# Other steps for the norms, the copies, the key parts, the masks, the expert loads and the list gather of a two-layer attention and expert kernel

## The edit

All of it moves work to other steps or other engines. In turn -1 the second part of batch 0's key split goes from GpSimd to VectorE, and the query stack waits for the query's parts alone. GpSimd runs one small `pow` ahead of its first use. The second layer's masks are made in four pieces at four steps of turn 0, not in one at step 1. The second key split of the first layer comes at step 12 rather than 7; the inverse deviation at 13 rather than 8. ScalarE reads finished `misc` banks ahead of the step's square. The output projection, the finish, the second norm and the rows come one or two steps later. The expert weights are issued at step 29 of turn 8 instead of 9, behind the stack of the second layer's batch 1, and the list is read back at step 24 of turn 9 instead of 18.

```diff
--- before.py
+++ after.py
@@ -82 +82 @@
 ATTEND_AT = (3, 5, 7, 8)
 XN_AT, QK_AT, GATE_AT, UP_AT, DOWN_AT = 0, (2, 4, 19, 23), (7, 24, 27), (13, 26, 33), 36
 SMALL_AT, TURN_SMALL_AT, COMBINE_AT = (6, 8, 14, 16, 18), 27, 27
-V1_AT, OT1_AT, S1_AT, XN2_AT, LG_AT = 9, 15, 17, 29, 35
-PART1_AT, REST_AT, PARTS23_AT = (3, 5, 20, 24), (4, 6, 21, 25), (5, 7, 22, 26)
-STATS_AT, RSTD_AT, NORM_AT = 7, 8, 23
-FINISH_AT, STATS2_AT, RSTD2_AT, RMS_AT, NORM2_AT, ROWS_AT, WRITE_ROWS_AT = 18, 19, 20, 21, 25, 32, 36
+V1_AT, OT1_AT, S1_AT, XN2_AT, LG_AT = 9, 15, 18, 30, 35
+PART1_AT, REST_AT, PARTS23_AT = (3, 5, 20, 24), (4, 6, 21, 25), (5, 12, 22, 26)
+STATS_AT, RSTD_AT, NORM_AT = 7, 13, 23
+FINISH_AT, STATS2_AT, RSTD2_AT, RMS_AT, NORM2_AT, ROWS_AT, WRITE_ROWS_AT = 19, 20, 21, 22, 27, 33, 36
+MASKS_AT = (16, 21, 27, 31)
 
 LOGIT_STEPS, EXP_AT, CUM_AT = (36, 37, 38, 39), 1, 2
 CHOICE_STEPS, RANK_AT, PLACE_AT = (0, 1, 11, 12, 13, 14, 15, 16), 10, (14, 16, 18, 21)
@@ -154 +155 @@
 
 EARLY = 2
 Q_AT, V_AT = (5, 7, 9), 13
-SUM_AT, PART1B_AT, SPLIT_AT, STACK_AT = (8, 10), (9, 11), (11, 16), 17
+SUM_AT, PART1B_AT, SPLIT_AT, STACK_AT = (10, 11), (11, 12), (12, 21), 17
 LATE_Q_AT, LATE_SUM_AT, LATE_STACK_AT = (16, 18, 21), (24, 25), 3
 LATE_PART1B_AT, LATE_SPLIT_AT = {False: (26, 27), True: (34, 35)}, {False: (26, 29), True: (34, 36)}
 O_LAST_AT, OT_AT, S_AT, SCALE_S_AT = 6, 9, 12, 15
 FIRST_TILE, LAST_TILE = STEPS + 2, STEPS * (B - 1) - 4
-TABLE_AT, LISTS_AT, FLOAT_AT, TURN_LISTS_AT, FETCH_FROM = 14, 18, 26, 27, 30
+TABLE_AT, LISTS_AT, FLOAT_AT, TURN_LISTS_AT, FETCH_FROM = 14, 24, 29, 30, 30
 GATHER, TX, TH, PRE, TANH, TM, TY, TADD, SEND, WEIGHTS = -12, 0, 3, 4, 5, 7, 9, 10, 14, 12
 Y_AT, Y_TANH_AT = 11, 17
 
@@ -479 +480 @@
         w2_sem = sem("w2_in")
         ident_done = sem("ident_done")
         half_done = sem("half_done")
+        pow_ready = sem("pow_ready")
         v_ones1_done = sem("v_ones1_done")
         nobody_done = sem("nobody_done")
         cum_zero = sem("cum_zero")
@@ -654 +656 @@
 
             def stack_first_queries():
 
-
-                wait_for(sp, part3_done, 0, 1)
+                wait_for(sp, part3_done, 0, 0)
                 for half in range(2):
                     for r, part in enumerate(Q_PART):
                         sp.dma_start(q_stack1[FD * r:FD * r + FD, 4 * half:4 * half + 4, :],
@@ -711 +712 @@
                     fill()
                 if batch(t - 1) and step == WRITE_ROWS_AT:
                     write_rows(t - 1)
-                if t == B and step == 9:
+                if t == B and step == STACK_AT + 12:
                     load_experts()
 
             def stack(b, n):
@@ -1231 +1232 @@
                 nc.scalar.activation(expd[:], shifted[:], ACT.Exp).then_inc(exp_logits_done.sem, 1)
 
             def first_step(t, step):
+                take_results(t, step)
                 if batch(t):
                     square(t, step)
+
+            def take_results(t, step):
                 if batch(t - 2) and step == EXP_AT:
                     exp_logits(t - 2)
                 if batch(t + 1):
@@ -1359 +1363 @@
                 i, g = QK[k]
                 wait_for(dve, part1_done, b, k)
                 if b > 0:
-                    wait_for(dve, part3_done, b - 1, k)
+                    wait_for(dve, part3_done, b - 1, max(k, 1))
                 nc.vector.tensor_tensor(rest[:, i, g], misc_bank_of("qk", b, k), parts[:, i, 0, g], ALU.subtract)\
                     .then_inc(rest_done.sem, 1)
+
+            def split_first_keys():
+
+                wait_for(dve, rest_done, 0, 1)
+                wait_for(dve, part2_done, 0, 0)
+                nc.vector.tensor_copy(parts[:, 1, 1, 0], rest[:, 1, 0]).then_inc(part2_done.sem, 1)
+                wait_for(dve, part2_done, 0, 1)
+                wait_for(dve, part3_done, 0, 0)
+                nc.vector.tensor_tensor(parts[:, 1, 2, 0], rest[:, 1, 0], parts[:, 1, 1, 0], ALU.subtract)\
+                    .then_inc(part3_done.sem, 1)
 
             def ffn_weights():
                 dve.wait_ge(w_sem, 5 * 16)
@@ -1591 +1605 @@
                 if batch(t + 1):
                     if step in REST_AT:
                         rest_of(t + 1, REST_AT.index(step))
+                    if t == -1 and step == REST_AT[1]:
+                        split_first_keys()
                 if batch(t):
                     if step - 2 in GATE_AT:
                         gated(t, GATE_AT.index(step - 2))
@@ -1879 +1895 @@
                     wait_for(pool, rms_step, b, n - 1)
                 if n == 0:
                     wait_for(pool, rstd2_step, b, 1)
+                    if b == 0:
+                        pool.wait_ge(pow_ready, 2)
                     if b > 0:
                         wait_for(pool, choice, b - 1, 0)
                         wait_for(pool, rows_done, b - 1, NB - 1)
@@ -1912 +1930 @@
                 g.indirect_dma_start(token_list, bass.IndirectOffsetOnAxis(ap=pos[:, n:n + 1], axis=0),
                                      token[:, n:n + 1], None).then_inc(listed, 16)
 
-            def second_masks():
+            def second_masks(n):
...
+                if n == 0:
+                    g.memset(mask[:], 0.0).then_inc(masks_done, 1)
+                    g.memset(ident_b[:], 0.0).then_inc(masks_done, 1)
+                if n < 2:
+                    rows = slice(64 * n, 64 * n + 64)
...
+                elif n == 2:
+                    wait_for(pool, part3_done, 1, 3)
+                    for tile_row in range(2):
...
+                else:
...
             def first_step(t, step):
                 if step % SLOTS == 0:
@@ -1946 +1972 @@
                         mask_squares(b, c, 1)
                 if step % SLOTS == 5 and batch(t):
                     mask_squares(t, step // SLOTS, 0)
-                if step in PARTS23_AT and batch(t + 1):
+                if step in PARTS23_AT and batch(t + 1) and (t, step) != (-1, PARTS23_AT[1]):
                     parts23(t + 1, PARTS23_AT.index(step))
                 if step == RSTD_AT and batch(t + 2):
                     inverse_std(t + 2)
@@ -1961 +1987 @@
                     place(NB * (t - 2) + at.index(step))
                 if t == 1 and step == 3:
                     before_select()
-                if t == 0 and step == 1:
-                    second_masks()
+                if t == 0 and step in MASKS_AT:
+                    second_masks(MASKS_AT.index(step))
 
             def second_consts(n):
 
@@ -2091 +2117 @@
             g.affine_select(out=ident[:], in_=ident[:], compare_op=ALU.not_equal, fill=1.0, base=0,
                             pattern=[[-1, P]], channel_multiplier=1).then_inc(ident_done, 1)
             pool.wait_ge(half_done, 1)
+            g.memset(rms[:, 0], 1.0).then_inc(pow_ready, 1)
+            pool.wait_ge(pow_ready, 1)
+            g.tensor_tensor(rms[:, 1], rms[:, 0], minus_half[:, 0:NB], ALU.pow).then_inc(pow_ready, 1)
             inverse_std(0)
             for turn in ALL_TURNS:
                 for t1, t2, step in steps_of_turn(turn):
```

More of the change, by code:

```diff
@@ L1913, in place @@
                                      token[:, n:n + 1], None).then_inc(listed, 16)
-            def second_masks():
[L1920 to L1924, removed]
+            def second_masks(n):
[4 more added lines that the diff above has]
+                    rows = slice(64 * n, 64 * n + 64)
+                    pool.wait_ge(masks_done, 2 + 4 * n)
+                    if n == 1:
+                        wait_for(pool, masked1, 0, 11)
                     for half in range(2):
@@ L1930, in second_masks @@
                             .then_inc(masks_done, 1)
[L1931 to L1940, removed]
+                    pool.wait_ge(masks_done, 6 + 4 * n)
+                elif n == 2:
+                    wait_for(pool, part3_done, 1, 3)
+                    for tile_row in range(2):
+                        rows = slice(64 * tile_row, 64 * tile_row + 64)
+                        pool.wait_ge(masks_done, 10 + 3 * tile_row)
+                        for view, fill in ((mask[rows, 1], BIG), (ident_b[rows, 1, 0:64], 1.0),
+                                           (ident_b[rows, 1, 64:P], 0.0)):
+                            g.affine_select(out=view, in_=view, compare_op=ALU.is_ge, fill=fill, base=62,
+                                            pattern=[[0, 64]], channel_multiplier=-1).then_inc(masks_done, 1)
+                    pool.wait_ge(masks_done, 16)
+                else:
+                    g.iota(number[:], [[1, TILES]], base=0, channel_multiplier=0, allow_small_or_imprecise_dtypes=True)\
+                        .then_inc(masks_done, 1)
+                    g.iota(token[:], [[P, B * NB]], base=0, channel_multiplier=1).then_inc(masks_done, 1)
             def first_step(t, step):
```

## What the kernel has to compute

```python
x = L0_attn_hidden_states                       # 8 x 512 x 128, FP32
xn = _layernorm(x)
s = _L0_attn_ref(xn, Wq, Wk, Wv, Wo)            # 16 heads: ((q k^T)^2 * mask) v over its row sums
g = _silu(_L0_ffn_ref(xn, w_gate, w_up, w_down))  # silu(x wg) * (x wu), times wd, hidden 384
x = x + s * g
xn = _layernorm(x)
s = _L1_attn_ref(xn, Wqa, Wqb, Wkva, Wkvb, Wout, bout)  # low rank, rope, causal softmax, 4 key heads
g = _silu(_L1_ffn_ref(xn, rms_w, gate_w, W1, b1, W2, b2))  # top 1 of 8 experts, hidden 512
return x + s * g
```

## Where the time went without the edit

| what | value |
|---|---|
| time, median of 3 | 849.25 us (849.05 to 849.56) |
| the profiled execution's own time | 848.03 us |
| its span | 846.3 us |
| PE busy | 738.6 us (87%) |
| DVE busy | 558.2 us (66%) |
| ACT busy | 455.0 us (54%) |
| POOL busy | 485.0 us (57%) |
| PE busy, 90 to 340 us (turns 1 to 6, roughly) | 46.0 to 47.3 us of each 50 |
| PE busy and granted clock, 390 to 440 us | 40.05 of 50 us, 0.71 |
| PE busy and granted clock, 440 to 490 us | 41.26 of 50 us, 0.74 |
| granted clock of the whole | 0.937 |

### Profiler output for the unedited kernel

How to read it: one execution, slowest core, us unless ns; L and a number is a source line. 1 busy time by engine, 2 the same in 40 slices (tenths; PEclk the granted TensorE clock), 3 DMA queues, 4 the chain that set the end, 5 groups by cost and what they waited for, 6 DMA issues and landing times.

```text
span 846.3 us, 16251 instructions
## 1 busy us (share of the span) xinstructions
PE 738.6 (87%) x5562; PEld 373.2 (44%) x5562; DVE 558.2 (66%) x1372; ACT 455.0 (54%) x919; POOL 485.0 (57%) x717
## 2 busy tenths in 40 slices
PE   3589999899999999889788799999899999899975
PEld 1224344444444444334343255555545555455422
DVE  4334746455554544446896688979888798788664
ACT  1456666566666666552033465556465564555683
POOL 3644637375756565763744656758567585355453
PEclk9789999999999999999757799999999999999975
DMA  3996757566856666621913232342432424312051
GB/s 85 123 143 71 90 75 72 89 78 89 87 80 75 77 77 87 81 42 54 219 32 49 92 50 106 109 119 89 118 126 91 130 73 118 132 71 98 35 150 50
DMA packets 73490, 76.83 MB, mean 91 GB/s; under 512 B 10473, under 2 KB 66146, under 8 KB 73408
## 3 DMA queue, kind: packets, MB, share of 16 engines
q1 hardware_dynamic: 68896, 70.75, 43.9%
q0 software_dynamic: 3552, 4.24, 2.0%
q10 hardware_dynamic: 960, 0.79, 0.8%
HBM read 13.37 MB, written 6.92 MB: 24 GB/s over the span
## 4 chain that ended last, share of the span: by engine, by line
PE 27%; SPq 10%; DVE 7%; POOL 7%; issue 5%; ACT 3%; DMA 3%; POOLq 0%; DVEq 0%; ACTq 0%
SPq L730 6%; PE ring_mr_pv L1077 6%; DVE ffn_stack L1663 3%; PE misc L1126 3%; PE misc L1118 3%; PE ring_mr_pv L1036 3%; PE av_er L1058 3%; POOL q_stack_probs L2018 2%; ACT q_stack_probs L1286 2%; SPq L632 2%; DMA token_list<-token,pos 1%; PE av_er L838 1%; SPq L738 1%; PE misc L1003 1%; PE misc L1086 1%
## 5 line engine op out<-in xcount | busy, mean ns | idle before, releaser
L1175 ACT ACTIVATE squares_experts<-ring_mr_pv 128x512 f32<-128x512 f32 x320 | 183.0, 604 | 138.9 <-PE ring_mr_pv L822 137.9
L1286 ACT ACTIVATE q_stack_probs<-av_er 128x512 f32<-128x512 f32 x320 | 174.1, 596 | 136.6 <-PE av_er L1058 136.1
L1663 DVE TENSOR_REDUCE ffn_stack<-ring_mr_pv 128x1 f32<-128x512 f32 (+3 forms) x352 | 205.6, 631 | 11.3 <-PE ring_mr_pv L1036 8.9
L1867 POOL TENSOR_SCALAR_AFFINE_SELECT squares_experts<-squares_experts 128x640 f32<-128x640 f32 (+2 forms) x192 | 86.9, 482 | 121.4 <-ACT squares_experts L1175 121.2
L2018 POOL TENSOR_SCALAR_AFFINE_SELECT q_stack_probs<-q_stack_probs 128x512 f32<-128x512 f32 x128 | 82.5, 666 | 88.8 <-ACT q_stack_probs L1286 88.3
L822 PE MATMUL ring_mr_pv<-q_stack_probs,k_stack_tiles 96*128 96x512 bf16 (+3 forms) x512 | 109.8, 305 | 4.5 <-DVE prep_project L1363 4.5
L838 PE MATMUL av_er<-squares_experts,v_ones_stack 128*32 128x512 f32 (+3 forms) x1024 | 97.3, 452 | 7.9 <-POOL squares_experts L1867 7.9
L1032 PE MATMUL ring_mr_pv<-mask,ident_b 64*128 64x64 bf16 (+2 forms) x704 | 87.1, 212 | 9.2 <-DVE ffn_stack L1663 8.5
L822 PEld LDWEIGHTS ring_mr_pv<-q_stack_probs,k_stack_tiles 96*128 96x128 bf16 x512 | 45.4, 101 | 78.6 <-issue 40.9
L2060 POOL DMA_INDIRECT expert_out<-sg_tile_out,gate_route x39 | 42.4, 1088 | 24.3 <-DVE sg_tile_out L1718 17.6
L879 PE MATMUL misc<-xnT_tanh,ffn_stack 128*128 128x512 f32 x96 | 54.3, 648 | 1.5 <-DVE ffn_stack L1381 1.2
(11 more groups left out here) (221 smaller groups left out, 1394.3 us busy)
## 6 DMA issues: line engine op xcount, KB each, us to landing
k_stack_tiles<-squares_experts SPq DMA_DIRECT2D x39, 578.0 KB, 3.2
q_stack_probs<-parts_rows SPq DMA_DIRECT2D x90, 128.0 KB
k_stack_tiles<-parts_rows SPq DMA_DIRECT2D x90, 128.0 KB
prep_project<-prep_project SPq DMA_DIRECT2D x36, 64.0 KB
ffn_stack<-prep_project SPq DMA_DIRECT2D x36, 64.0 KB
x_all<-L_attn_hidden_states SPq DMA_DIRECT2D x8, 256.0 KB, 8.0
rows<-sg_tile_out SPq DMA_DIRECT2D x8, 256.0 KB, 2.3
squares_experts<-L_ffn_W SPq DMA_DIRECT2D x1, 2048.0 KB, 7.8
```

What stands on the lines that cost most here:

```text
L1175: nc.scalar.activation(squares[:, c % 2, slot], ring[:, n % RING], ACT.Square)\
L1286: nc.scalar.activation(probs[:, u % 2, group_at(n)].rearrange("p h q -> p (h q)"), er[:, n % ER], ACT.Exp, scale=EXP_SCALE).then_inc(exp_d ...
L1663: nc.vector.tensor_reduce(maxima[:, i, h0:h0 + heads], mr[:, (MB * b + n) % MR, 0:heads * keys].rearrange("p (h k) -> p h k", h=heads), AX ...
L1867: g.affine_select(out=view, in_=view, compare_op=ALU.is_ge, fill=0.0, base=0, pattern=pattern, channel_multiplier=-1).then_inc(masked1.sem, 1)
```

## A guess before measuring

The prediction took TensorE, busy 47.3 of 50 us, to bound the first layer's full turns. Terms 2 + 5 + 3 + 1 = 11 us, less 2, gave 849.25 - 9 = 840 us, range 832 to 847 us.

## Measured

The edit saved 2.8% of the run time.

The changed kernel takes 825.27 us (823.33 to 826.22, four runs) where the kernel before takes 849.15 us beside it. The ratio is 0.9721, with a 95% interval of 0.9697 to 0.9744: 23.7 us faster, outside the predicted range of 832 to 847 us. Slow executions, more than 1.5% above the fastest of the same kernel, are left out of the ratios; there were only two, both of the kernel with the join put back, whose ratio so rests on the other two of its four.

What follows compares the result with a forecast made beforehand.

Steps and rivals of the forecast that it cites:

- the first layer's rounds: First layer's full turns: reading result banks earlier was to win 2 us over the eight turns.
- the join: Where the two layers meet: 5 us from issuing the stack before expert loads, 3 us from reading the token list later.
- the start: Turn -1: VectorE splitting the keys' last part in parallel lets the key stack issue earlier, 1 us.
- 2 taken off: 2 us deducted for expert weights colliding with later stacks and for the later list coming nearer to the first tiles.
- the four moves counted on: Earlier bank reads 2 us, stack before expert loads 5, later list read 3, key split on VectorE 1.
- only part of the other 2.7 us: First layer's full turns: TensorE busy 47.3 of 50 us, so reordering could win back only part of the rest.
- off that path: First layer's turns: steps moved by one or two were held not to lie on TensorE's bounding path; no gain counted.
- the loads: Where the layers meet: stack ahead of expert loads takes about 13 us of issue off the chain; 5 us gain.
- the gap: Before the kernel change, 445 to 450 us: VectorE and TensorE run dry; removing this and a little more counted 5 us.
- The list: Second layer's token list, read six steps later so GpSimd's masks go first: 3 us gain.
- the way to the other side: Later expert issue delays SyncE, a gap reappears in turn 9, squares behind reads stall TensorE: 854 us; chance of slower 0.10.

Runs made afterwards that it cites:

- the join put back: Changed kernel with expert loads, list gather, its conversion and turn, and the second layer's early sums and splits at their old steps; ratio 0.9734, about 826.6 us.

## Afterwards

### Why the prediction was right in direction and wrong in size

The prediction said 840.0 us, range 832 to 847 us, with 2 us from the first layer's rounds, 8 from the join, 1 from the start and 2 taken off. Measured were 825.27 us. The direction was right; the sizes were not, and two of the four moves counted on gave next to nothing.

**Main cause.** Most of the 23.7 us, about 19, come from two orders of instructions in the first layer's turns. ScalarE reads a finished result bank before it takes the step's square, so that TensorE finds the bank free; with that alone the kernel before took 0.9838 of its time (13.8 us less; 8.9 us by the trace's span), and put back alone in the changed kernel it cost 13.2 us (0.9876 less 0.9721), of which the trace bears out 10 to 12. And GpSimd masks the squares before it does the second key split and the inverse deviation; put back alone, that cost 4.4 us in time (0.9773) and 7.8 us by the trace's span (831.1 against 823.3 us). Both together on the kernel before gave 19.2 us (0.9774, interval 14 to 25 us). Of the rest, about 2 us are the earlier first scores at the start, and round 7 gained 4.5 us in all, most of it by the second layer's later splits.

**The first layer's rounds: 2 us forecast, 13.5 measured in rounds 1 to 6.** This is the step that failed most. The prediction took TensorE's 47.3 us of busy time in 50 for a floor, of which "only part of the other 2.7 us" could come back, and called the steps that move by one or two "off that path"; GpSimd's second split and deviation, moved by five steps, got no term at all and are worth 1.1 us a round. Per round of 43.8 us TensorE was busy for 40.74 us and stood for 3.06 us; after the change it was busy for 40.11 us of 41.74 and stood for 1.63 us. So the trace held a bound of 3 us a round, 18 us in six, and the sum used 2 us in eight. Each wait in the list is 0.2 to 0.9 us long and looks like nothing, but every round has them all. Also, the busy time itself fell by 0.6 us with the same 295 matmuls at full clock, so a part of the "busy" was standing too. The Trainium skill says in "Perfetto Trace Analysis", section "Tensor Engine Instruction (MATMUL, LD_WEIGHTS)", that the profiler estimates the end of such an instruction and does not observe it; the 40.74 and 40.11 us for the same matmuls agree.

**The start: 1 us forecast, 7.8 measured.** The mechanism was right: VectorE's key split has the key stack issued 1.2 us sooner and the first scores 2.3 us sooner. What was left out is the turn behind it. GpSimd's second split and deviation stood ahead of the first masks there; with those two put back in the changed kernel the first down projection came at 66.0 us instead of 61.8, 4.3 us: 2.2 us of waiting for masks, and 6.8 us at half clock with it. The reads ahead of the squares give another 0.8 us (68.8 against 69.5 us with that edit alone).

**The join: 5 us forecast for the loads, -1.0 measured.** The prediction read the chain rightly up to the stack: the expert loads stood ahead of it, and the engines ran dry behind it. The step that failed is that this issue was all that held the stack, and that the gap would close with it. First, the next in SyncE's queue were maxima rows that VectorE had yet to make: with the loads moved and the second layer's early splits at their old steps, SyncE stood 7.3 us for them, the stack's last copy came 1.5 us sooner than before (49.3 us after the last down projection, not 50.9) and the join was 1.5 us shorter (70.8 us, not 72.3). Second, the same change moved GpSimd's split of batch 1's keys later; VectorE waits 5.1 us for it ahead of those maxima, the last copy lands after 52.3 us and the join takes 73.3 us, 2.5 more. Third, the gap lies behind the stack: 18.87 us from the last copy to the mask that ends it, before and after, most of it GpSimd's work, and VectorE is busy for 1.05 us of five as it was for 1.01. The old steps have a risk of their own, which moving the loads takes away: in four traces the maxima rows issued right behind the loads took from 3.0 to 7.6 us, and the join from 71.4 to 76.8 us with them. The times (0.9738 with the early splits back, 0.9734 with the loads and the list back as well) are too coarse to show it.

**The list: 3 us forecast, at most 0.6 measured.** The wait of GpSimd shrank from 12.0 to 2.5 us as foreseen. That others would gain by it is what failed: 40 exponentials into the second layer the changed kernel is 0.6 us ahead of the kernel before, and 0.1 us ahead of the changed kernel with loads, list and early splits put back.

**Round 7: not forecast, 4.5 us measured.** The early splits of the second layer's batch 0 fall into it. With their old steps back alone, GpSimd keeps TensorE waiting for 4.3 us at once, with a stretch at half clock, and the round takes 48.8 us. Net of what the join loses by them, about 1.5 us remain.

**What was taken off: 2 us for collisions, and the way to the other side.** No collision of the expert weights with a stack shows in the waits. The gap in turn 9 stayed, as the other side had it, but not for its reason: the chain into the gap does not go over SyncE's later loads. Squares stalled TensorE nowhere: putting results first made the rounds shorter, because a square still waited 7 to 8 us a round for its scores, time in which the result could be read.

### What to carry to other kernels

A bottleneck engine that is busy 93% of a steady stretch still has 7%, and in a kernel that repeats the stretch eight times this is a larger sum than any gap that one sees in the timeline; list its waits for one repetition, add them up however small, and multiply. Where an engine that works in order has both a result that is already there and an input that is still being made, the result goes first; and work that nobody waits for goes behind the one that the bottleneck waits for. When moves at a join are judged, follow the chain to the next in-order queue: taking 13 us of issue out of SyncE's way gained 1.5 us, because the next item in its queue was not ready either. And a wait of 2 us in front of TensorE can cost 4, when its clock falls.

### What the runs showed of the hardware

TensorE's clock has two levels in these traces, full (2.4 GHz) and half (1.2 GHz). With the early splits back alone, a stall of 4.3 us that ends at 354.4 us, with half clock from inside it and groups of matmuls of 1.9 us that had taken 1.1, shows as a mean granted clock of 0.93 over round 7, and the round grew by 4.0 us. The Trainium skill puts it this way in "TensorE: Matmul & The Clock Gate", section "What's actually happening": "the default state is throttled, and activity releases the throttle." This trace agrees: the clock fell while TensorE was busy for 0.04 us of 4.3 (350.1 to 354.4 us).

Less expected were stalls of the same size in the middle of steady rounds. With the early splits back alone, rounds 4 and 5 took 45.61 us at a clock of 0.96 and 47.45 us at 0.93, while the changed kernel, whose instructions in these rounds are the same, took 42.15 and 41.74 us at 1.00. Two windows of the kernel with the early splits back, inside round 5:

```profile
268.00:272.00 4.00, 0.05 (x1) 0.06 (x1) 0.69 (x1) 0.92 (x2) 0.51 (x2) 0.83 1.07 97
272.00:276.00 4.00, 4.00 (x16) 1.59 (x17) 1.94 (x10) 2.62 (x6) 1.36 (x3) 0.50 0.65 120
```

All four compute engines stand for most of 4 us while the DMA engines are full (a share of 1.07), and half clock follows. The two instructions that end it wait for something that the profile names only "remote". The first two lines are TensorE's work for them:

```profile
265.84 0.38 PE L823 MATMUL ring_mr_pv<-q_stack_probs,k_stack_tiles 96*128 96x384 bf16 x2
266.15 0.42 PE L839 MATMUL av_er<-squares_experts,v_ones_stack 128*32 128x128 f32 x8
271.08 1.57 ACT L1176 ACTIVATE squares_experts<-ring_mr_pv 128x512 f32<-128x512 f32 x3 [4.45 <-remote]
271.20 0.69 DVE L1418 COPY av_sb<-av_er 128x512 f32<-128x512 f32 x1 [3.84 <-remote]
```

In undisturbed rounds the same square is released by "PE ring_mr_pv L823", and the same copy by "PE av_er L839". Here their records end at 266.2 and 266.6 us, and their readers start 4.6 to 4.9 us later. Since a matmul's end is modelled, this looks like TensorE not having finished: the stall would lie in TensorE itself or in what it reads and writes, and not in another engine. That is a reading of two records, not shown by a run.

The two rounds with such stalls took 3.5 and 5.7 us more, with the clock that goes along. The changed kernel has one at the like place in round 4, of 0.80 us, and the clock does not fall. What starts them is open. That the DMA engines are full then is seen, but it is not enough: the changed kernel has a share of 1.17 in round 6 with TensorE busy throughout,

```profile
300.80:304.80 4.00, 4.00 (x34) 1.36 (x27) 2.64 (x6) 2.20 (x6) 3.76 (x8) 1.00 1.17 120
```

Stalls of over 1.5 us with a "remote" release in the first layer stand in four of the eight traces (ScalarE's order put back, both edits on the kernel before, the join put back, the early splits put back), once or twice each. Whether they come and go between executions of one kernel is not traced, as each kernel has one trace; it would fit the 827 to 843 us of the kernel with the join put back. The intervals of these experiments, half-widths of 0.0045 to 0.008, were too wide for differences of 1 or 2 us.
